# Edge convolution on one core: the order of TensorE's work within a step

## The diff under test

Within a step TensorE's order becomes turn, first layer, upper parts of picking (`wide`), messages, sums, lower parts (`narrow`); the order was turn, first layer, messages, sums, lower parts, upper parts. The last tile of a segment keeps its upper parts at the very end, since they close the accumulation. In a step that begins a segment (`k + 1 in picked`) messages and sums stay ahead of all picking, since the accumulator is still being copied out. On VectorE, once the last one-hots of all are due, they are all made ahead of the scan; elsewhere its order is the same.

```diff
--- before.py
+++ after.py
@@ -983,7 +983,7 @@
                 n = 0
                 for k in range(NI + 3):
                     upto = ahead[min(k, NI)]
-                    early = max(n, upto - 4)
+                    early = total if upto == total else max(n, upto - 4)
                     if k == NI + 2:
                         dve.wait_ge(acc_ps, 1)
                     elif k >= 2:
@@ -1181,18 +1181,18 @@
                         pe.matmul(ps_g[h * C:(h + 1) * C, h, :], xtab[0:PN, n % TN, 2, :],
                                   oh[0:PN, n % NOH, h * GE:(h + 1) * GE], start=False, stop=False)
 
-                def select(n, upto):
-                    if n < upto and n % TN == 0:
-                        parts = (wide, narrow)
-                    else:
-                        parts = (narrow, wide)
+                def select(n, upto, between):
                     for m in range(n, upto):
                         if m < TN and (m % TG == 0 or m == n):
                             pe.wait_ge(x_lo, m // TG + 1)
                         pe.wait_ge(oh_ready, m + 1)
-                        parts[0](m)
+                        if m % TN < TN - 1:
+                            wide(m)
+                    between()
                     for m in range(n, upto):
-                        parts[1](m)
+                        narrow(m)
+                    if n < upto and upto % TN == 0:
+                        wide(upto - 1)
 
                 def last_piece(m, i, h):
                     pe.wait_ge(last_r_ready, h + 1)
@@ -1300,11 +1300,15 @@
                     hidden_layer(k)
                     if k <= 1:
                         last_piece(2 * k, *LAST_GROUPS[2 * k])
-                    if 1 <= k < LAST:
+                    if 1 <= k < LAST and k + 1 in picked:
                         older(k)
-                    if k + 1 in picked:
                         pe.wait_ge(x_sb, taken.index(k + 1) + 1)
-                    select(n, n + fill[k])
+
+                    def older_between():
+                        if 1 <= k < LAST and k + 1 not in picked:
+                            older(k)
+
+                    select(n, n + fill[k], older_between)
                     n += fill[k]
                 turn(NI - 3)
                 pe.wait_ge(hid_sb, NI - 1)
```

## What the kernel has to compute

```python
# x: (6250, 64) f32; src, dst: (200000,) int32, dst sorted
mean = jnp.mean(x, axis=0)
var = jnp.mean(jnp.square(x - mean), axis=0)
xn = (x - mean) * jax.lax.rsqrt(var + 1e-5) * gamma + beta
xi, xj = xn[dst], xn[src]
feat = jnp.concatenate([xi, xj - xi], axis=-1)      # (200000, 128)
h = jax.nn.relu(feat @ W1 + b1)                      # hidden size 128
msg = h @ W2 + b2                                    # 64 channels
agg = jax.ops.segment_max(msg, dst, num_segments=6250)
agg = jax.nn.relu(jnp.where(jnp.isfinite(agg), agg, 0.0))
out = layernorm(x + agg)                             # over the channels, no scale
```

## The kernel as it stood

| | us | share of the span |
|---|---|---|
| median of three runs (1708.94 to 1712.83) | 1712.63 | |
| the profiled execution | 1711.62 | |
| its span | 1709.7 | |
| TensorE matmul busy | 1599.4 | 94% |
| TensorE weight load busy | 873.0 | 51% |
| VectorE busy | 1293.0 | 76% |
| ScalarE busy | 872.4 | 51% |
| GpSimd busy | 1286.4 | 75% |

### Its profile

One profiled execution on the slowest core, in us unless ns is written; L12 is line 12 of the kernel. 1 busy time (PEld: TensorE's weight loads), 2 busy tenths in 40 slices (PEclk: granted clock), 3 DMA queues, 4 the chain that ended last, 5 costly groups with the idle time before them and its releaser, 6 DMA issues. The chain is left out here.

```text
span 1709.7 us, 31787 instructions
## 1 busy us (share of the span) xinstructions
PE 1599.4 (94%) x12117; PEld 873.0 (51%) x12305; DVE 1293.0 (76%) x2070; ACT 872.4 (51%) x968; POOL 1286.4 (75%) x1356
## 2 busy tenths in 40 slices
PE   4579999999999999999999999999999999999994
PEld 3334555555555555555555555555555555555552
DVE  5558787787877877878878778778787787787853
ACT  4555554455455554555555455555554545545553
POOL 7777777777777777777777777777777777777776
PEclk7679999999999999999999999999999999999997
DMA  7744444453444444434444444444434544444441
GB/s 179 220 133 117 101 120 119 118 125 100 125 111 126 110 111 131 123 102 121 114 126 108 111 130 125 114 109 115 127 105 101 139 114 118 116 117 120 102 99 31
DMA packets 132833, 202.32 MB, mean 118 GB/s; under 512 B 74828, under 2 KB 76937, under 8 KB 132648
## 3 DMA queue, kind: packets, MB, share of 16 engines
q0 software_dynamic: 43440, 85.03, 24.1%
q1 hardware_dynamic: 87946, 115.04, 21.2%
q10 hardware_dynamic: 1294, 0.20, 0.1%
HBM read 189.19 MB, written 12.60 MB: 118 GB/s over the span
## 5 line engine op out<-in xcount | busy, mean ns | idle before, releaser
L532 POOL DMA_INDIRECT xb<-b_dram,src_ix x1248 | 1182.6, 948 | 380.4 <-issue 336.2
L944 DVE TENSOR_SCALAR oh<-ps_k 128x1024 bf16<-128x1024 bf16 x1372 | 850.0, 679 | 1.0
L1174 PE MATMUL ps_g<-oh,xtab 128*128 128x512 bf16 x2556 | 587.4, 380 | 27.5 <-issue 26.2
L1174 PEld LDWEIGHTS ps_g<-oh,xtab 128*128 128x128 bf16 x2744 | 253.2, 98 | 348.2 <-issue 66.9
L706 ACT ACTIVATE best<-ps_mr 128x512 f32<-128x512 f32 x196 | 116.9, 597 | 533.6 <-PE ps_mr L1224 530.3
L1181 PE MATMUL ps_g<-oh,xtab 128*64 128x512 bf16 x2744 | 329.5, 379 | 0.8 <-DVE oh L944 0.8
L997 DVE TENSOR_TENSOR best<-ps_acc,last_key 128x336 f32<-128x336 f32 x196 | 99.2, 506 | 267.2 <-PE ps_mr L1224 265.2
L711 ACT ACTIVATE hid<-ps_h,bias 128x1024 f32<-128x1024 f32 x196 | 218.5, 1115 | 155.9 <-PE ps_h L1243 102.0
L1018 DVE TENSOR_TENSOR_SCAN runmax<-rb,runmax,ps_mr 128x512 f32<-128x512 bf16 x196 | 250.0, 1276 | 59.8 <-PE ps_mr L1218 58.2
L667 ACT ACTIVATE best<-best,ones 126x1024 bf16<-126x1024 bf16 x196 | 225.1, 1149 | 6.4
L1218 PE MATMUL ps_mr<-hid,w 128*64 128x512 f32 x784 | 214.1, 624 | 14.5 <-ACT best L706 14.5
(11 more groups left out here) (181 smaller groups left out, 534.4 us busy)
## 6 DMA issues: line engine op xcount, KB each, us to landing
kb<-keys_dram SPq DMA_DIRECT2D x98, 504.0 KB
rb<-reset_dram SPq DMA_DIRECT2D x98, 256.0 KB
xb<-b_dram,src_ix POOLq DMA_INDIRECT x1248
src_t<-in_src SPq DMA_DIRECT2D x56, 256.0 KB
aw<-a_dram SPq DMA_DIRECT2D x196, 31.5 KB
a_dram<-oh SPq DMA_DIRECT2D x6, 672.0 KB, 3.6
xwin<-xp_dram SPq DMA_DIRECT2D x196, 10.5 KB
out<-y SPq DMA_DIRECT2D x182, 10.5 KB
```

What stands on the lines that cost most here:

```text
L532: pool.indirect_dma_start(xb[:, u, t, h, :], None, b_dram[:, :], bass.IndirectOffsetOnAxis(ap=src_ix[:, b, q + t, h:h + 1], axis=0))\
L944: dve.tensor_scalar(oh[0:PN, n % NOH, :], node_keys_ps, n % TN + 0.5, None, ALU.is_equal).then_inc(oh_ready, 1)
L1174: last = pe.matmul(ps_g[:, h, :], xtab[0:PN, t, 0:2, :].rearrange("p w c -> p (w c)"), oh[0:PN, n % NOH, h * GE:(h + 1) * GE], start=t == ...
```

## A guess before measuring

TensorE was taken as the bound, busy 392.75 of the middle 400 us. Group ends 26 us plus segment ends 3 us, less perhaps 6 us for double counted slack, gave +23 us: 1735 us, range 1711 to 1752.

## Measured

The kernel now needs 0.98% more time.

The change made the kernel slower: 1727.72 us (six runs, 1726.86 to 1728.83) against 1711.33 us (six runs, 1708.94 to 1712.83), a ratio of 1.0098 with a 95% interval of 1.0085 to 1.0111, so +16.4 us. The span of the profiled execution grew from 1709.7 to 1726.0 us.

The account below looks back on a forecast made before the run.

Parts of the forecast that it names:

- The messages would end near 5.9 us into the step: Ordinary step: upper picking (2.97 us) goes ahead of the messages, so VectorE's scan ends near 7.2, before the turn at 7.85.
- an ordinary step would still fit: Ordinary step: VectorE comes about 1.9 us late, yet the sixth tile's one-hot is made at 3.0, wanted at about 3.9.
- About 2 us lost for each of 13 groups, 26 us: Group-closing steps: normalising and bias make VectorE about 4 us late, the sixth one-hot 1.2 to 2 us late; 26 us.
- About 3 us at the ends of segments: At 28 segment ends few tiles follow the messages, so the turn or a one-hot is late; 0.1 us each, 3 us.
- An ordinary step costs TensorE nothing: Ordinary steps: the change only rotates TensorE's order, adding and removing no matmul, so no loss was counted there.
- at best the change could have given 1698 us: Other side: TensorE spares about 0.1 us per weight-width change, VectorE's slack absorbs the groups; about 1698 us; faster 0.13.
- Nothing was expected of the first steps and the tail: First steps and the stretch after the last tiles: the prediction had no term for either.
- the group term: Ends of groups of windows: late one-hots cost about 2 us for each of 13 groups, 26 us.
- double counting: Short steps: perhaps 6 us set against the losses, for estimates that count slack twice.

## Looking back

### Why the prediction was right in direction and near in size, and which of its steps failed

The forecast was 1735 us (1711 to 1752), +23 us, with slower as the likeliest; measured were 1727.72 us against 1711.33 us before, +16.4 us. **The cause of the slowdown** is VectorE's time at the ends of groups. The new order on TensorE gives VectorE its messages 6.1 us after the turn instead of 2.9 us. VectorE's scan, and everything behind it, slips by as much. In an ordinary step VectorE has the slack. Where a group of seven windows closes, 1.2 us of adding the bias and 2.1 us of layer-norm sums are added, the four one-hots behind them (matrices of 0 and 1 by which TensorE picks rows) are made in the next step, and TensorE, which now wants the one-hots first, waits. With the old order put back in only the 39 steps around these ends the kernel took 1710.65 us; with the new order in only those 39, 1725.47 us; with the new order everywhere but those operations of VectorE made short for 12 of the 13 groups, 1709.82 us.

Point by point:

- *The messages would end near 5.9 us into the step, the scan just before the next turn with some 0.6 us to spare, VectorE would come to the next step 1.9 us late, and an ordinary step would still fit.* Right. In the step that starts at 809.15 us the messages ended 6.06 us behind the turn and the scan 0.57 us before the next one; in the step that starts at 826.79 us, two behind the end of the group, VectorE's first operation (the mask, L997) started 1.72 us behind the turn, and that step took the 7.89 us of an ordinary one.
- *About 2 us lost for each of 13 groups, 26 us.* The mechanism was right, the size was not: the 39 steps lost 19.25 us, 1.48 us a group. VectorE came to the step behind the end some 4 us late, as forecast (the mask 3.89 us behind the turn at 817.11 us). Most of the loss sits in that step, 14.7 us in all, +1.84 us where it has 7 tiles and neither begins nor ends a segment (a segment is the 49 tiles that pick the rows of one step); the step that closes the group lost 0.31 us on the mean (forecast 0.4). It is least where the step that ends the group also begins a segment and so keeps the old order: those three groups lost 0.3 to 1 us in all.
- *About 3 us at the ends of segments.* Mostly not there: the 21 such steps outside the group ends grew by 2.2 us together. All but one of those with three tiles or more grew by some 0.06 us, little more than ordinary steps did. Of the four with two tiles three grew by 0.18 or 0.19 us and one, close behind the end of a group, by 0.55 us.
- *An ordinary step costs TensorE nothing.* A miss: each of 7 or 8 tiles grew by about 0.05 us (7.85 to 7.89, 8.50 to 8.54), and all steps outside the group ends together by 6.19 us. One thing that changed is the turn's weight load, which no longer runs ahead of its matmul. Weight load and matmul of the turn in the kernel before, and the step behind it:

```profile
807.52 0.57 PEld L1224 LDWEIGHTS ps_mr<-ident,runmax 128*128 128x128 f32 x4
807.74 0.60 PE L1224 MATMUL ps_mr<-ident,runmax 128*128 128x128 f32 x4
808.07 0.90 PEld L1233 LDWEIGHTS ps_h<-ident,xb 128*128 128x128 f32 x8
808.17 1.04 PE L1233 MATMUL ps_h<-ident,xb 128*128 128x128 f32 x8
...
809.05 0.60 PE L1243 MATMUL ps_h<-best,aw 126*128 126x512 bf16 x2
...
809.58 1.08 PE L1218 MATMUL ps_mr<-hid,w 128*64 128x512 f32 x4
...
810.94 1.68 PE L1181 MATMUL ps_g<-oh,xtab 128*64 128x512 bf16 x14
...
812.78 2.97 PE L1174 MATMUL ps_g<-oh,xtab 128*128 128x512 bf16 x13 [0.16 <-issue]
...
815.58 0.60 PE L1224 MATMUL ps_mr<-ident,runmax 128*128 128x128 f32 x4
```

and in the changed one, where the turn stands behind the 64-wide matmuls:

```profile
826.79 0.42 PEld L1224 LDWEIGHTS ps_mr<-ident,runmax 128*128 128x128 f32 x4 [0.41 <-issue]
826.79 0.66 PE L1224 MATMUL ps_mr<-ident,runmax 128*128 128x128 f32 x4
...
827.28 1.04 PE L1233 MATMUL ps_h<-ident,xb 128*128 128x128 f32 x8
...
828.15 0.60 PE L1243 MATMUL ps_h<-best,aw 126*128 126x512 bf16 x2
...
828.81 2.97 PE L1174 MATMUL ps_g<-oh,xtab 128*128 128x512 bf16 x13
...
831.71 1.08 PE L1218 MATMUL ps_mr<-hid,w 128*64 128x512 f32 x4
...
833.07 1.68 PE L1181 MATMUL ps_g<-oh,xtab 128*64 128x512 bf16 x14
...
834.68 0.66 PE L1224 MATMUL ps_mr<-ident,runmax 128*128 128x128 f32 x4
```

  From the turn to the first layer it is 0.49 us instead of 0.43. Three other passages moved too: from the last matmuls of the first layer (L1243) to what follows it 0.66 us instead of 0.53, from the upper parts to what follows them 2.90 instead of 2.80, from the lower parts 1.61 instead of 1.84. These three cancel and leave the turn's 0.06 us, as much as the step grew. Why each of them moved was not tried.
- *TensorE bounds the kernel, because it is busy 98% of the middle; at best the change could have given 1698 us.* This step failed: TensorE is a limit, but not the only one. GpSimd issues 1248 gathers one each 1.25 us (0.95 us and 0.30 us of issue), 1560 us in a row, and TensorE, just as long at its own work, waited 5.1 us for the last of them at the end. With 2744 matmuls taken out of the kernel before it still took 1709.92 us (one timed run), and TensorE waited 214.4 us for gathers. The kernel had two limits side by side, so the change could lose and could hardly win, whatever it did on TensorE. GpSimd's share of busy time, 75%, hid this, as it leaves the issue time out. The Trainium skill names this limit (Perfetto Trace Analysis, What "DMA-bound" means): a kernel can be bound on the sequencer that issues the DMAs, where its track is solid with them. By that rule, the trace agrees in part: gather follows gather for 1560 us, but the track is not solid, since 0.30 us lie between each two.
- *Nothing was expected of the first steps and the tail.* Both gave time back. In the first step with tiles TensorE, which used to wait 8.62 us for ScalarE ahead of the messages and do its 14 upper matmuls behind them (3.90 us), now does these ahead of that wait (-4.15 us). In the last step with tiles VectorE makes the one-hots ahead of the scan (-1.33 us); TensorE used to wait for them, last at 1652.56 us. With TensorE's old order but VectorE's new one that step took 8.50 us for 9.88, so this gain is VectorE's alone. And the tail shrank by 5.32 us, since a TensorE that comes 20 us late no longer waits for the last gathers.

So the forecast of +23 us met, by chance, the +22.95 us that the changed kernel had lost by the start of its last step with tiles: the group term was 7 us too large, some 6 us were taken off for double counting, some 4 us of growth in ordinary steps were left out, and so was the net gain of 2.5 us up to the second turn. Another 6.65 us came back behind that point, which makes +16.3 us.

### What to carry to other kernels

When the order of work is changed on the engine that is full, follow the engine it feeds: find the result that it now gets later, and add up what that engine must do behind it in its worst step, not in the mean one, before the first engine asks again. Before asking what a change can win, look for a second engine whose queue has no gap: its instructions times their spacing, issue time and all, against the span; to take a piece of work away from the supposed bottleneck tests it in one run. Matmul busy time can rise when TensorE is starved, so read the waits on the weight loads and the number of matmuls in a stretch.

### What the runs showed of the hardware

- An indirect gather of 128 rows occupied GpSimd for 0.948 us and the next started 0.30 us later, 1.25 us apiece, whatever TensorE did (321 operations of GpSimd in the 400 us from 600 us with 3000 matmuls of TensorE beside them, 320 with 2230).
- The matmuls' records undercount TensorE's waits: in the changed kernel the matmuls of the upper parts are put down as idle for one-hots for 6.8 us, their weight loads for 36.1 us, and the steps around the ends of groups lost 19.25 us. Each of these matmuls counts about 0.38 us as busy, while at full rate one starts each 0.216 us.
- Upper parts started one each 0.216 us and the 64-wide lower parts, which alternate between two halves of the columns, one each 0.10 us, so a tile costs 0.43 us and 0.20 us.
- Without the lower parts of picking TensorE stood still in between for gathers, and its mean granted clock from 600 to 1000 us was 0.93 of full speed, where it was 1.00 (2.4 GHz) in the kernel before.
